# Rope attention with two fronts in its plan instead of three, and two in pieces in the routed feed-forward

### What does this kernel compute?

```python
h = _layernorm(x) * (1 + ca) + sa
x = x + ga * _L0_attn_ref(h, wq, wk, wv, wo)      # causal softmax attention with rope
h = _layernorm(x) * (1 + cb) + sb
x = x + gb * _L0_ffn_ref(h, ...)
# _L0_ffn_ref, x_flat = h:
hid = silu(x_flat @ rw1.T + rb1)
logits = (hid @ rw2.T + rb2)[:, :N_EXPERTS] + gates[None, :]
topv, topi = top_k(logits, 2); sm = softmax(topv)
coeff = zeros_like(logits).at[rows, topi].set(sm)
base = x_flat @ W.T + bias
xa = einsum('ni,eri->ner', x_flat, A)
out = base + einsum('ner,eor->no', xa * coeff[:, :, None], B)
# the second layer (decayed linear attention, ternary feed-forward) is not touched
```

### What was edited?

`FRONTS` goes from 3 to 2, so that the plan of the attention holds the fronts of row groups 3 and 2. The fronts of groups 1 and 0 (`FIRST` and `SECOND`) are in `routed_ffn`: lift and project of the first ahead of the loop, its residual after tile 0, its normalization after tile 1, its turn and modulation after tile 2; the second's lift, project, normalization and turn after tiles 3, 4, 5 and 6. `add_rows` is split into `residual`, `newton` and `normalize`; in the feed-forward the Newton steps are replaced by a square root on ScalarE (`take_root`) and a reciprocal on VectorE (`invert`). The router's steps for the next row groups move by some tiles. In the planner's model the rows of a shift come 5.4 us after the copy for the first three steps and 3.6 us for the others, instead of 3.2; the density up to which `repeated` fills with repeats is 0.75 for the plan's first 75 us and 0.62 behind, instead of 0.65.

```diff
--- before.py
+++ after.py
@@ -320,7 +320,8 @@
 
 
 
-    def __init__(self, nc, ctx, x, attn, v_all, ident, mods, gates):
+    def __init__(self, nc, ctx, x, attn, v_all, ident, eps, mods, gates):
+        self.eps = eps
         self.nc, self.x, self.attn, self.v_all, self.ident, self.gates = nc, x, attn, v_all, ident, gates
         sb = lambda n, s, dt=F32: ctx.enter_context(nc.sbuf_tensor(f"fe_{n}", s, dt))
         self.wo = sb("wo", [P, KD, D])
@@ -334,7 +335,7 @@
         self.root = sb("root", [P, GT])
         self.rstd = sb("rstd", [P, GT])
         self.factor, self.shift = mods[:, 0, 1, 1, :], mods[:, 0, 1, 0, :]
-        self.sem = Stage(nc, ctx, "fe", "wo", "atr", "aT", "y", "upd", "xn", "tr", "mod", "vec")
+        self.sem = Stage(nc, ctx, "fe", "wo", "atr", "aT", "y", "upd", "stats", "std", "xn", "tr", "mod", "vec")
         self.links = 0
 
     def hT(self, g):
@@ -370,7 +371,7 @@
             if t % 2:
                 last.then_inc(self.sem["y"], 1)
 
-    def add_rows(self, v, n, out):
+    def residual(self, v, n, out):
 
         nc, g = self.nc, ROWS_ORDER[n]
         chain = Chain(v, self.sem["vec"], self.links)
@@ -387,8 +388,15 @@
             chain.did(nc.vector.bn_stats(self.stats[:, t, :], self.rows(g)[:, t, :]))
         chain.settle()
         for t in range(GT):
-            chain.did(nc.vector.bn_aggr(self.mv[:, t, :], self.stats[:, t, :]))
-        chain.settle()
+            last = nc.vector.bn_aggr(self.mv[:, t, :], self.stats[:, t, :])
+        last.then_inc(self.sem["stats"], 1)
+        self.links = chain.n
+
+    def newton(self, v, n):
+
+        nc = self.nc
+        chain = Chain(v, self.sem["vec"], self.links)
+        v.wait_ge(self.sem["stats"], n + 1)
         chain.link(nc.vector.tensor_scalar(self.root[:], self.mv[:, :, 1], LN_EPS, None, ALU.add))
         chain.did(nc.vector.tensor_scalar(self.half[:], self.root[:], -0.5, None, ALU.mult))
         chain.link(nc.vector.tensor_scalar(self.guess[:], self.root[:].bitcast(U32), 1, None,
@@ -399,13 +407,27 @@
             chain.link(nc.vector.tensor_tensor(self.root[:], self.rstd[:], self.rstd[:], ALU.mult))
             chain.link(nc.vector.tensor_tensor(self.root[:], self.root[:], self.half[:], ALU.mult))
             chain.link(nc.vector.scalar_tensor_tensor(self.rstd[:], self.root[:], 1.5, self.rstd[:], ALU.add, ALU.mult))
+        self.links = chain.n
+
+    def take_root(self, a, n):
+        a.wait_ge(self.sem["stats"], n + 1)
+        self.nc.scalar.activation(self.root[:], self.mv[:, :, 1], ACT.Sqrt, bias=self.eps[:])\
+            .then_inc(self.sem["std"], 1)
+
+    def invert(self, v, n):
+        chain = Chain(v, self.sem["vec"], self.links)
+        v.wait_ge(self.sem["std"], n - FRONTS + 1)
+        chain.link(self.nc.vector.reciprocal(self.rstd[:], self.root[:]))
+        self.links = chain.n
+
+    def normalize(self, v, n):
+        g = ROWS_ORDER[n]
         if n:
             v.wait_ge(self.sem["tr"], n)
         for t in range(GT):
-            last = nc.vector.tensor_scalar(self.xn[:, t, :], self.rows(g)[:, t, :], self.mv[:, t, 0:1],
-                                           self.rstd[:, t:t + 1], ALU.subtract, ALU.mult)
+            last = self.nc.vector.tensor_scalar(self.xn[:, t, :], self.rows(g)[:, t, :], self.mv[:, t, 0:1],
+                                                self.rstd[:, t:t + 1], ALU.subtract, ALU.mult)
         last.then_inc(self.sem["xn"], 1)
-        self.links = chain.n
 
     def turn(self, pe, n, out):
         pe.wait_ge(self.sem["xn"], n + 1)
@@ -574,7 +596,7 @@
 HALF = GN // 2
 WARM = 4
 FRONT = ("lift", "project", "rows")
-FRONTS = 3
+FRONTS = 2
 STEPS = [(g, cq) for g in range(HGROUPS) for cq in (range(GROUPS) if g < HGROUPS - 1 else (3, 2, 1, 0))]
 
 
@@ -591,9 +613,9 @@
 LAST_STEP = {g: s for s, (g, _) in enumerate(STEPS)}
 FRONT_STEP = [STEPS.index((HGROUPS - 1, g)) for g in ROWS_ORDER[:FRONTS]]
 
-SWITCH, MASKS, SEEN, FREE, TURN, ROWS, CUT, LOAD = 0.09, 0.14, 0.3, 0.1, 0.45, 3.2, 1.0, 30.0
+SWITCH, MASKS, SEEN, FREE, TURN, ROWS, CUT, LOAD = 0.09, 0.14, 0.3, 0.1, 0.45, (5.4, 3.6), 1.0, 30.0
 SECOND_LOAD, PARTS = 70.0, 4.0
-WINDOW, DENSE = 3.4, 0.65
+WINDOW, DENSE, EARLY = 3.4, (0.75, 0.62), 75.0
 BEAM = 250
 LIFT, PROJECT, NORM = 0.95, 3.6, 9.5
 pair = lambda w: 0.012 + 0.437e-3 * w
@@ -676,7 +698,7 @@
         at = begin("shift", s.free[b], s.part[s.shifted])
         act = max(s.act, at + TURN + SEEN) + 0.55
         add("shift", at, ("shift", s.shifted, (b,)),
-            s._replace(pe=at + TURN, act=act, free=put(s.free, (b, act + FREE)), row=s.row + (act + ROWS,),
+            s._replace(pe=at + TURN, act=act, free=put(s.free, (b, act + FREE)), row=s.row + (act + ROWS[s.shifted > 2],),
                        shifted=s.shifted + 1))
     if s.turned < len(s.sums):
         b = singles(s)[0]
@@ -776,7 +798,7 @@
             idle = step(new, kinds[i + 1])[1] - new.pe if i + 1 < len(kinds) else 0.0
             spare = int(min(idle, s.dve - new.pe - SEEN) / length)
             dense = sum(b - max(a, new.pe - WINDOW) for a, b in streams if b > new.pe - WINDOW)
-            lacking = round((DENSE * WINDOW - dense - length) / length) if at > WINDOW else 0
+            lacking = round((DENSE[at > EARLY] * WINDOW - dense - length) / length) if at > WINDOW else 0
             again = max(0, min(4, spare), min(2, lacking))
             _, at, new = step(s, kind, again)
         streams = streams[-20:] + [(at, new.pe)]
@@ -968,7 +990,9 @@
                     if entry[0] == "lift":
                         feed.take_lifted(v, entry[1], banks_of(entry))
                     if entry[0] == "project":
-                        feed.add_rows(v, entry[1], banks_of(entry))
+                        feed.residual(v, entry[1], banks_of(entry))
+                        feed.newton(v, entry[1])
+                        feed.normalize(v, entry[1])
                     if entry[0] == "rows":
                         v.wait_ge(sem["vg"], HGROUPS)
                         feed.modulate(v, entry[1], banks_of(entry))
@@ -1140,7 +1164,7 @@
                     "vec")
         ROUTE, WTR, BASE, ROWS = bank[2], (bank[3], bank[7]), bank[4:7], bank[0:2]
         ORDER = [g * GT + t for g in ROWS_ORDER for t in range(GT)]
-        FIRST = GROUPS - 1
+        FIRST, SECOND = FRONTS, FRONTS + 1
 
         with nc.Block() as block:
             @block.sync
@@ -1221,13 +1245,22 @@
                         base(i + 1)
                     if i < TILES:
                         expand(i)
-                    if t == 0 and n + 1 < GROUPS:
+                    if t == 0 and 0 < n < GROUPS - 1:
+                        hidden(n + 1)
+                    if t == 1 and n + 1 < GROUPS:
                         logits(n + 1)
-                    if t == 2 and n + 2 < GROUPS:
-                        hidden(n + 2)
-                    if i == 1:
+                    if i == 2:
                         feed.turn(pe, FIRST, ROWS)
+                    if i == 3:
+                        pe.wait_ge(feed.sem["mod"], KD * SECOND)
+                        feed.lift(pe, SECOND, ROWS)
+                    if i == 4:
+                        feed.project(pe, SECOND, ROWS)
+                    if i == 6:
+                        feed.turn(pe, SECOND, ROWS)
                     if t == 3 and 0 < n < GROUPS:
+                        if n == 1:
+                            pe.wait_ge(feed.sem["mod"], KD * GROUPS)
                         ahead.turn_rows(pe, n - 1, ROWS)
 
             @block.scalar
@@ -1259,10 +1292,14 @@
                 for i in range(TILES):
                     n, t = divmod(i, GT)
                     take_turned(i)
-                    if t == 1 and n + 1 < GROUPS:
+                    if t == 0 and 0 < n < GROUPS - 1:
+                        sigmoid(n + 1)
+                    if t == 2 and n + 1 < GROUPS:
                         shares(n + 1)
-                    if t == 2 and n + 2 < GROUPS:
-                        sigmoid(n + 2)
+                    if i == 1:
+                        feed.take_root(a, FIRST)
+                    if i == 5:
+                        feed.take_root(a, SECOND)
                     if t == 1 and n:
                         ahead.root(a, n - 1)
                     if t == 3 and n:
@@ -1275,13 +1312,13 @@
                 gp.wait_ge(sem["gbias"], 1)
                 for n in range(GROUPS):
                     g = ROWS_ORDER[n]
-                    if n == FIRST:
-                        gp.wait_ge(feed.sem["xn"], GROUPS)
+                    if n >= FIRST:
+                        gp.wait_ge(feed.sem["xn"], n + 1)
                     rows = feed.rows(g)
                     nc.gpsimd.tensor_tensor(rows, rows, gbias[:].unsqueeze(1).to_broadcast([P, GT, D]),
                                             ALU.add).then_inc(sem["plus"], 1)
                 ahead.signs(gp)
-                for n in range(FIRST):
+                for n in range(GROUPS - 1):
```

(25 more changed lines are left out.)

### What did one profiled run look like?

How to read it: one execution, slowest core, us unless ns; L and a number is a source line. 1 busy time by engine, 2 the same in 40 slices (tenths; PEclk the granted TensorE clock), 3 DMA queues, 4 the chain that set the end, 5 groups by cost and what they waited for, 6 DMA issues and landing times. The chain is left out here.

```text
span 1515.3 us, 27197 instructions
## 1 busy us (share of the span) xinstructions
PE 1397.6 (92%) x10496; PEld 1050.2 (69%) x10496; DVE 954.0 (63%) x1597; ACT 744.9 (49%) x1444; POOL 426.3 (28%) x378
## 2 busy tenths in 40 slices
PE   3888999999999967979999999989999999997897
PEld 1455444444444544558899999979899898997786
DVE  5787898988998566653535354452756657358353
ACT  1122668878778821434535545343453434343453
POOL 3100001012000012103525345152543605244352
PEclk8897999999999987989999999999999999999899
DMA  4154100202000001020000101010010101102000
GB/s 175 56 168 135 42 2 25 63 2 66 22 2 2 3 0 59 1 91 1 8 32 19 46 15 50 12 37 17 29 64 25 61 14 36 46 1 84 29 28 28
DMA packets 32113, 60.36 MB, mean 40 GB/s; under 512 B 6259, under 2 KB 16244, under 8 KB 29940
## 3 DMA queue, kind: packets, MB, share of 16 engines
q1 hardware_dynamic: 31988, 58.64, 11.7%
HBM read 42.63 MB, written 15.73 MB: 39 GB/s over the span
## 5 line engine op out<-in xcount | busy, mean ns | idle before, releaser
L940 DVE TENSOR_REDUCE ra_pm<-psum 128x2 f32<-128x1024 f32 (+3 forms) x320 | 326.2, 1061 | 51.7 <-PE psum L1019 29.8
L995 ACT ACTIVATE ra_prob<-psum 128x512 f32<-128x512 f32 (+3 forms) x640 | 297.5, 542 | 86.9 <-PE psum L1049 81.1
L1067 PE MATMUL psum<-ra_prob,vg 128*32 128x256 f32 (+2 forms) x2176 | 166.1, 393 | 1.0 <-ACT ra_sums L1003 0.6
L96 PE MATMUL psum<-h1h,ahead_wh 128*128 128x512 f32 x384 | 161.8, 421 | 5.1 <-PEq L72 4.8
L1019 PE MATMUL psum<-kst,qst 48*128 48x512 f32 (+3 forms) x876 | 156.6, 411 | 4.4 <-DVE ra_pm L940 3.1
L98 PE MATMUL psum<-h1h,ahead_wl 128*128 128x512 f32 x384 | 152.5, 397 | 0.0
L97 PE MATMUL psum<-h1l,ahead_wh 128*128 128x512 f32 x384 | 152.0, 396 | 0.0
L1049 PE MATMUL psum<-qst,kst 50*128 50x512 f32 (+3 forms) x640 | 128.9, 424 | 6.8 <-DMA qst<-ra_srow 3.7
L1019 PEld LDWEIGHTS psum<-kst,qst 48*128 48x128 f32 x876 | 77.9, 191 | 75.5 <-DVE ra_pm L940 37.0
L2055 DVE TENSOR_TENSOR x<-x,psum 128x512 f32<-128x512 f32 x56 | 38.2, 687 | 140.1 <-PE psum L98 140.1
L1948 POOL TENSOR_TENSOR da_ssum<-da_ssum,fe_upd 128x512 f32<-128x512 f32 x64 | 85.2, 1331 | 125.7 <-ACT fe_upd L1701 125.7
(11 more groups left out here) (243 smaller groups left out, 3120.0 us busy)
## 6 DMA issues: line engine op xcount, KB each, us to landing
qk_parts<-part SPq DMA_DIRECT2D x16, 512.0 KB, 4.8
ahead_raw<-in_wpair SPq DMA_DIRECT2D x8, 1024.0 KB, 6.0
kst<-qk_parts SPq DMA_DIRECT2D x96, 64.0 KB, 2.4
qst<-qk_parts SPq DMA_DIRECT2D x96, 64.0 KB, 2.4
mod_wm<-in_wmod SPq DMA_DIRECT2D x2, 1536.0 KB, 7.9
ternary<-da_tout SPq DMA_DIRECT2D x24, 128.0 KB, 2.0
fe_wo<-in_wo SPq DMA_DIRECT2D x9, 256.0 KB, 3.1
x<-in_x SPq DMA_DIRECT2D x1, 2048.0 KB, 13.8
```

The source lines that it names most:

```text
L96: nc.tensor.matmul(out, a[0], b[0], start=start, stop=False)
L940: nc.vector.tensor_reduce(pm[:, s % 2, t, 2 * pr:2 * pr + 2, p], bank.whole[:, banks[0]:banks[0] + 2, 0:w], AX.X, ALU.max).then_inc(sem["r ...
L995: nc.scalar.activation(prob[:, b % NB, h, off:GN], bank[entry[-1][h % 2]][:, off:GN], ACT.Exp, scale=float(DK) ** -0.5).then_inc(sem["exp" ...
L1067: last = nc.tensor.matmul(AV[h * VW:(h + 1) * VW, on], vg[:, gi % 2, kb, h, :], prob[:, b % NB, h, on], start=(kb == 0), stop=(kb == GT * ...
```

### What were the times without the change?

| What | Value |
|---|---|
| time, median of 3 runs | 1513.16 us (1505.39 to 1519.01) |
| the profiled execution: own time, span | 1517.04 us, 1515.3 us |
| mean granted TensorE clock | 0.961 |
| busy PE, DVE, ACT, POOL | 1397.6, 954.0, 744.9, 426.3 us |
| PE busy in 500 to 540 us (end of rope attention), clock | 38.60 of 40.00 us, 1.00 |
| PE busy in 540 to 580 us (last front, start of the feed-forward), clock | 25.20 of 40.00 us, 0.74 |
| PE busy in 580 to 620 us, clock | 32.48 of 40.00 us, 0.86 |
| PE busy in 620 to 660 us, clock | 35.42 of 40.00 us, 0.89 |

### Faster or slower?

Faster: a run takes 1.4% less time than it did.

The changed kernel takes 1491.69 us (median of 4 runs, 1490.67 to 1492.15), the kernel before 1514.26 us (1505.39 to 1519.01) in the same comparison: a ratio of 0.9857, 95% interval 0.981 to 0.9903. The profiled execution took 1492.07 us, its span is 1490.3 us, its mean granted clock 0.973.

What follows compares the result with a forecast made beforehand. Where the change acts, chains were taken to bound the kernel, and TensorE the feed-forward's loop. 18.8 us off the attention's end, less 4.5 in the feed-forward, plus 2 gave 16.3 us: 1513.16 to about 1497 us, range 1485 to 1509.

Steps and rivals of the forecast that it cites:

- The front at the attention's end: Between the attention's last head output and the feed-forward: with two fronts the stage ends at about 549.4, taking away 18.8 us.
- The feed-forward: In the feed-forward, which gets the front back: it becomes some 4 to 5 us longer, 4.5 in the sum.
- The second front's lift, project and turn: On TensorE, the bound in the feed-forward's loop: their time adds in full, an estimated 6 to 7.6 us.
- VectorE's chain of residual, Newton steps and normalization: Ahead of the feed-forward's loop, 8.76 us: an estimated 6 us of it come out of the path.
- What the rest gives back: In the feed-forward: the second front's VectorE work and the square roots' table loads on ScalarE cost an estimated 4 us.
- The attention's first group: In the attention's first group, clock at 0.68: more repeats and later shift rows may bring 2 us, taken as gain.
- The strongest way to the other side: Attention's new plan loses clock or waits in later groups; 5% is 23 us, about 1520 us; slower by over 1%: 0.04.
- the lower density: In the attention's plan behind 75 us: fewer repeats may cost a clock drop where there was none.

### Why was the prediction right, and where it was not?

The forecast was 1497 us, 1485 to 1509, faster; the kernel took 1491.69 us, against 1514.26 us before. Side and range held. One term of the sum was mis-sized, and its cause was misread; another came near the measured one in part by luck.

**The main cause.** Two gains of unlike kind add up to the 1.43% (ratio 0.9857, 0.981 to 0.9903). The smaller one is the planner's new numbers, above all its later shift rows (the maxima of a step's rows, which ScalarE copies and a DMA brings into TensorE's operand ahead of the scores): with the planner's new numbers alone, in the kernel before with its three fronts, the ratio was 0.9947 (0.9928 to 0.9965), 0.53% or about 8 us. The last head output of the attention then comes at 538.24 us, as in the change (538.60 us). What is left to the change, 0.9947 - 0.9857 = 0.90% or about 13.6 us, lies behind that output, and is the larger gain: the third front taken from the attention's end, where nothing ran beside it. Between these two kernels the stretch from the last head output to the feed-forward shrinks from 20.17 to 1.51 us, and the feed-forward grows from 104.01 to 109.10 us: 18.66 - 5.09 = 13.57 us.

With the changed plan kept and this front alone put back at the attention's end the ratio was 0.9947 as well (0.9915 to 0.9978). That is the weaker evidence: in its profile 7.56 us of the loss lie ahead of the front, where the clock fell, and its four quickest runs are only 7 to 10 us above the change. Each of these ratios is known to 0.2 to 0.5%, 3 to 7 us. And the two gains add only with the new numbers in: with the old ones the kernel with the moved front was 0.47% slower than the kernel before.

**The front at the attention's end: foreseen.** The step was that the stage would end 18.8 us sooner behind its last head output. In the traces the stretch from the last head output to the feed-forward's first transpose shrank from 20.27 to 1.51 us, by 18.76 us. It could be read ahead of time since the chain there was a bare line of lift, project, residual, Newton steps, normalization, turn and modulation, one waiting for the other.

**The feed-forward: foreseen in sum, in part by luck.** The step was 4 to 5 us more; it was 5.39 us in the profiles before and after (103.71 to 109.10 us). Over all profiles of this case it is nearer to 7 us: the feed-forward took 100.03 to 104.01 us in the four with one front in it, 107.44 to 110.61 us in the six with two. Its parts:

- The second front's lift, project and turn take 1.09, 3.72 and 1.09 us on TensorE, 5.9 us where 6 to 7.6 us were estimated.
- VectorE's chain of residual, Newton steps and normalization was to leave the path for 6 us. From the first weighted tile (`ff_wxa`) to the second it is 2.73 us instead of 9.76, 7.03 us less.
- What the rest gives back was put at 4 us. From the first weighted tile to the next layer it is 90.37 us instead of 82.64, so it gave back 7.73 + 7.03 - 5.9 = 8.9 us. About half of it, 4.4 us, is between the tenth and the eleventh tile: TensorE waits there for a copy on ScalarE that stands behind work for the next layer. Timeline of the kernel after:

```profile
613.81 1.88 ACT L1549 CAST ahead_wh<-ahead_raw 128x2048 fp32r<-128x2048 f32 x1
615.60 0.36 ACT L1286 COPY ff_wxaT<-psum 128x256 f32<-128x256 f32 x1
...
616.01 1.13 PE L1226 MATMUL psum<-ff_wexp,ff_wxaT 128*128 128x256 f32 x4 [3.70 <-ACT ff_wxaT L1286]
```

- What stands ahead of the first weighted tile became 2.3 us shorter, which the forecast didn't have. GpSimd adds the bias rows of two groups there instead of three, and a VectorE instruction that stood beside the third takes 0.29 us instead of 2.38. Timelines, first before, then after:

```profile
581.51 6.95 POOL L1281 TENSOR_TENSOR x<-x,ff_gbias 128x1024 f32<-128x1024 f32 x3 [37.78 <-DVE ff_gbias L1362]
...
586.23 2.38 DVE L1319 TENSOR_TENSOR ff_pick<-ff_iota,ff_topf 128x128 f32<-128x128 f32 x1
```
```profile
553.21 4.65 POOL L1318 TENSOR_TENSOR x<-x,ff_gbias 128x1024 f32<-128x1024 f32 x2 [18.13 <-DVE ff_gbias L1399]
...
557.92 0.29 DVE L1356 TENSOR_TENSOR ff_pick<-ff_iota,ff_topf 128x128 f32<-128x128 f32 x1
```

So the sum came out near the forecast since the part that was too small, 8.9 us for 4, was largely set off by these 2.3 us and by the 1 us more that left VectorE's path.

**The attention's first group: the mis-sized term.** The step was that more repeats, by the clock, and later shift rows "may bring 2 us". The last head output came 9.29 us earlier. And the forecast looked first to the clock, which had fallen to 0.68 in 120 to 140 us. The runs showed another thing:

- With the old density of repeats put back into the changed kernel it took 1492.32 us (ratio 0.9891), close to the change's 1491.69 us (0.9857, and the intervals overlap), with the clock at 1.00 in 120 to 160 us. With the old shift rows put back instead it took 1515.95 us. The planner's time for the shift rows is the number that counts.
- The planner held the rows of a shift ready 3.2 us after their copy; on the chip it was 5.26 us in step 1, the second, of which 1.60 us went by while the DMA queue still issued another transfer. TensorE works its list in order, so it stood at the scores of that step while the maxima behind them in the list would have fed VectorE. VectorE, whose work is nearly all maxima there, did 73 reductions in 105 to 200 us and idled 14.6 us before them; in the change 80 and 7.3 us.
- With these waits alone taken away, in the kernel before and in its own order (the first four steps' scores leave the shift rows out), it took 1505.74 us beside 1513.91 us, 79 reductions and 7.7 us idle, and the last head output came 8.0 of the 9.29 us earlier (in the profile of its quickest run). So the waits, with the clock falls that hang on them, are most of the attention's gain.
- The clock alone is the smaller part in the plan for two fronts with the old numbers. Matmuls that only fill its waits raised the mean clock of its runs (0.965 to 0.969, without them 0.947 to 0.961) and took its ratio from 1.0047 to 0.9998 (1514.14 us beside 1513.73 us): 0.49% of the 1.90% by which it is behind the change. VectorE then did 74 reductions in 105 to 200 us and idled 13.4 us, about as with the waits left empty in the kernel that is the change but for the old shift rows (74 and 14.3 us). So a filled wait starves VectorE as an empty one does.

**The strongest way to the other side came true beside the change, not in it.** It was that a plan made anew loses clock or waits, for about 1520 us. With two fronts and the planner's old numbers the kernel took 1517.08 us, 0.47% slower than before (0.16 to 0.77%). The stretch behind its last head output is as short as in the change, but with the old shift rows put back into the change that output comes at 560.09 us, 12.2 us later than in the kernel before: the order made anew loses about as much as the moved front gives, or more. The forecast put it down to the lower density; it was the old shift rows.

**What stays open.** Without the waits of the first four steps the two-front order of the old numbers takes 1508.74 us, 17 us more than the change. Its profile, of its longest run, puts this into the attention: the last head output comes at 559.03 us, 20.4 us later than in the change. It falls behind step by step: ScalarE has done 45.8 us of its exps by 215 us where the change has 50.3, and 257.9 where the change has 272.5 by 500 us, with a mean clock of 0.99 in 250 to 500 us. Which pieces of the order cost it is not settled. Nor is it shown why the clock fell late in the attention in the kernel with the front put back (0.90 in 300 to 350 us), which has the change's order there: its runs went from 1498.62 to 1517.59 us, those of the change from 1490.67 to 1492.15. And how the 8 us of the waits divide between VectorE's idle time and the clock in the kernel before was not separated there, since both went together.

### What carries over to other kernels?

A stage's last chain with nothing beside it is a gain that can be priced ahead of time: by the gap between the last piece of other work and the next stage's start (18.8 us foreseen, 18.76 us measured), less what the chain costs where it goes. Where an engine works a planned list in order, compare the plan's delays with those of the trace; here one was 2 us too short in the second step, and waits of 3.2 us in the first four steps cost some 8 us, with the starved VectorE and the lower clock that came with them. When the list is made anew, measure it apart from the change that made it necessary.

### What was unexpected of the hardware?

The clock can stay at its lower level while TensorE hardly idles: with two fronts and the old numbers it was 0.50 in 180 to 200 us and 0.52 in 200 to 220 us, with TensorE busy 19.93 and 19.82 of 20 us, in the profile of the longest of ten runs (1531.63 us). Ahead of the fall, in 172 to 178 us, TensorE was busy 4.87 of 6 us, with a wait of 0.54 us for the shift rows that ended at 176.07 us. In 220 to 224 us the clock was 1.00 again.

Some of VectorE's instructions in the feed-forward grow by microseconds when GpSimd adds the bias rows. Timeline of the kernel after, the two adds on GpSimd and the VectorE groups beside them and later:

```profile
572.34 2.36 POOL L1318 TENSOR_TENSOR x<-x,ff_gbias 128x1024 f32<-128x1024 f32 x1 [14.47 <-DVE fe_xn L428]
...
572.51 0.41 DVE L1385 TENSOR_TENSOR ff_res<-psum,gates 128x256 f32<-128x256 f32 x1
...
572.96 2.02 DVE L1391 TENSOR_TENSOR x<-x,ff_res 128x256 f32<-128x256 f32 x1
...
577.70 0.42 DVE L1391 TENSOR_TENSOR x<-x,ff_res 128x256 f32<-128x256 f32 x1
...
594.96 2.35 POOL L1318 TENSOR_TENSOR x<-x,ff_gbias 128x1024 f32<-128x1024 f32 x1 [20.26 <-DVE fe_xn L428]
...
595.00 3.42 DVE L1497 TENSOR_SCALAR ahead_xn<-x,ahead_mv,ahead_std 128x256 f32<-128x256 f32 x4
...
598.81 0.44 PE L1217 MATMUL psum<-ident,ff_wxa 128*128 128x128 f32 x2 [2.79 <-DVE ff_wxa L1376]
```

The sum of 128x256, of two operands in SBUF, takes 2.02 us instead of 0.42 and ends about 0.3 us behind the add on GpSimd, while the instruction ahead of it, with one operand in PSUM, takes 0.41 us beside the same add; the normalization of four tiles takes 3.42 us (1.38 us for the same four in the kernel before), and TensorE waits 2.79 us for what follows it. The Trainium skill, "SBUF — State Buffer", section "SBUF: two separate sides", says that VectorE, in an instruction with two SBUF inputs or in a 2-port mode, and GpSimd contend for a shared port pair: the one that starts first holds it for its whole instruction, and the other stands still. These rows agree with it.
